# Latent attention: one bank for scores and one for transposed scores, values weighed in four 32-column strips

## What was changed

The probabilities of four heads are kept in four buffers, and `weigh` runs once for four heads: each head's matmul has a stationary of 32 columns and writes 32 partitions of its own; first those over the first 128 keys for all four heads, then those over the last 128. GpSimd, idle here before, places the values once per batch, instead of VectorE. The masks' matmuls cover the two diagonal blocks (256 columns) in place of all three (384). Scores have two banks of their own, and transposed scores two others, in place of both kinds alternating by unit. The matmuls of the two heads alternate. In the setup `ps_s[0]` became `ps_s` and `ps_s[1]` became `ps_st`, and this part of the diff is left out here.

```diff
@@ -1102,17 +1102,17 @@
         val = s.sb("val", [P, NT, H, HS + 1])
+        values = s.sb("values", [P, 2, H, ROW])
         qp = [s.sb(f"qp{k}", [P, T], F32R) for k in range(2)]
         kp = [s.sb(f"kp{k}", [P, T], F32R) for k in range(2)]
         q2 = [s.sb(f"q2{k}", [P, T], F32R) for k in range(2)]
         neg = [s.sb(f"neg{k}", [P, 2, 2]) for k in range(2)]
         mpad = [s.sb(f"mpad{k}", [P, 2, P], F32R) for k in range(2)]
-        prob = [s.sb(f"prob{k}", [P, 2, 3 * P]) for k in range(2)]
-        vpad = s.sb("vpad", [P, 2, H, P])
+        prob = [s.sb(f"prob{k}", [P, 2, 3 * P]) for k in range(4)]
         sumT = s.sb("sumT", [P, T])
         rcp = s.sb("rcp", [P, 2, GH])
         y = s.sb("y", [P, 2, GH, HS])
-        ps_s = [s.psum(f"s{k}", [P, 2, CH]) for k in range(2)]
+        ps_s, ps_st = s.psum("s", [P, 2, CH]), s.psum("st", [P, 2, CH])
         ps_q = [s.psum(f"q{k}", [P, CH]) for k in range(2)]
@@ -1137,7 +1137,7 @@
-        PEEL = 3
+        PEEL = 4
@@ -1165,7 +1165,18 @@
             nc.gpsimd.memset(zeros[:], 0.0).then_inc(zeros_set, 1)
-
+            nc.gpsimd.memset(values[:, :, :, HS + 1:], 0.0)
+            pool.wait_ge(started, 1)
+            pool.wait_ge(v_read, 4)
+            need, done = tools(pool)
+
+            def place(b):
+                need("pv_done", b * G)
+                done(nc.gpsimd.tensor_copy(values[:, :, :, 0:HS + 1], val[:, bass.ds(b * 2, 2), :, :]), "v_placed")
+
+            place(0)
+            with pool.Fori(1, B) as b:
+                place(b)
@@ -1222,16 +1233,19 @@
+            def diagonal(o):
+                return o[:, 0:3 * P].rearrange("p (c x) -> p c x", c=3)[:, 0:3:2, :]
+
             def scores(b, u):
                 g = u // 2
                 need("got_k", b * G + g + 1)
-                need("exp_done", b * U + u - 1)
-                for i in range(2):
-                    nc.tensor.matmul(ps_s[u % 2][:, i, 0:3 * P], identb[:], causal3[:], start=True, stop=False, skip_group_check=True)
-                for i in range(2):
-                    r = slice(ROW * (2 * (u % 2) + i), ROW * (2 * (u % 2) + i + 1))
-                    o = ps_s[u % 2][:, i, :]
+                need("max_ready", b * U + u)
+                heads = [(slice(ROW * (2 * (u % 2) + i), ROW * (2 * (u % 2) + i + 1)), ps_s[:, i, :]) for i in range(2)]
+                for r, o in heads:
+                    nc.tensor.matmul(diagonal(o), identb[:], diagonal(causal3), start=True, stop=False, skip_group_check=True)
+                for r, o in heads:
                     nc.tensor.matmul(o[:, 0:P], qp[g % 2][r, 0:P], kp[g % 2][r, 0:P], start=False, stop=False, skip_group_check=True)
+                for r, o in heads:
                     last = nc.tensor.matmul(o[:, P:3 * P], qp[g % 2][r, P:T], kp[g % 2][r, :], start=False, stop=True, skip_group_check=True)
@@ -1244,27 +1258,27 @@
                 need("q2_ready", b * U + u + 1)
-                for i in range(2):
-                    nc.tensor.matmul(ps_s[u % 2][:, i, 0:3 * P], identb[:], causal3T[:], start=True, stop=False, skip_group_check=True)
-                for i in range(2):
-                    r = slice(ROW * (2 * (u % 2) + i), ROW * (2 * (u % 2) + i + 1))
-                    o = ps_s[u % 2][:, i, :]
+                need("exp_done", b * U + u)
+                heads = [(slice(ROW * (2 * (u % 2) + i), ROW * (2 * (u % 2) + i + 1)), ps_st[:, i, :]) for i in range(2)]
+                for r, o in heads:
+                    nc.tensor.matmul(diagonal(o), identb[:], diagonal(causal3T), start=True, stop=False, skip_group_check=True)
+                for r, o in heads:
                     nc.tensor.matmul(o[:, 0:T], kp[g % 2][r, 0:P], q2[u % 2][r, :], start=False, stop=False, skip_group_check=True)
+                for r, o in heads:
                     last = nc.tensor.matmul(o[:, T:T + P], kp[g % 2][r, P:T], q2[u % 2][r, P:T], start=False, stop=True, skip_group_check=True)
                 done(last, "st_done")
-            def weigh(b, u):
-
-                need("exp_done", b * U + u + 1)
-                if u == 0:
-                    need("v_ready", b + 1)
-                if u % 2 == 0:
-                    need("sum_copied", b * G + u // 2)
-                for i in range(2):
-                    h = 2 * u + i
-                    first, final = h % GH == 0, h % GH == GH - 1
-                    nc.tensor.matmul(ps_o[:, 0:T], vpad[:, 0, h, :], prob[u % 2][:, i, 0:T], start=first, stop=False, skip_group_check=True)
-                    last = nc.tensor.matmul(ps_o[:, P:T], vpad[:, 1, h, :], prob[u % 2][:, i, T:T + P], start=False, stop=final, skip_group_check=True)
+            def weigh(b, g):
+
+                need("exp_done", b * U + 2 * g + 2)
+                need("sum_copied", b * G + g)
+                heads = [(ps_o[ROW * a:ROW * a + ROW], GH * g + a, prob[(2 * g + a // 2) % 4][:, a % 2, :]) for a in range(GH)]
+                if g == 0:
+                    need("v_placed", b + 1)
+                for o, h, p in heads:
+                    nc.tensor.matmul(o[:, 0:T], values[:, 0, h, :], p[:, 0:T], start=True, stop=False, skip_group_check=True)
+                for o, h, p in heads:
+                    last = nc.tensor.matmul(o[:, P:T], values[:, 1, h, :], p[:, T:T + P], start=False, stop=True, skip_group_check=True)
                 done(last, "pv_done")
@@ -1285,19 +1299,22 @@
                     rep(b + 1, 0)
-                if u % 2 and u >= 3:
-                    turn_back(b, (u - 3) // 2)
-                elif u == 1 and not first:
-                    turn_back(b - 1, G - 1)
-                if u:
-                    weigh(b, u - 1)
-                elif not first:
-                    weigh(b - 1, U - 1)
+                if u % 2:
+                    if u >= 3:
+                        weigh(b, (u - 3) // 2)
+                    elif not first:
+                        weigh(b - 1, G - 1)
+                else:
+                    if u >= 4:
+                        turn_back(b, u // 2 - 2)
+                    elif not first:
+                        turn_back(b - 1, G - 2 + u // 2)
             rep(0, 0)
             scores(0, 0)
             walk(pe, unit)
-            weigh(B - 1, U - 1)
+            turn_back(B - 1, G - 2)
+            weigh(B - 1, G - 1)
             turn_back(B - 1, G - 1)
@@ -1329,8 +1346,8 @@
                 need("st_done", n + 1)
-                need("pv_done", n - 1)
-                done(nc.scalar.activation(prob[u % 2][:], ps_s[u % 2][:, :, 0:3 * P], ACT.Exp, scale=SC), "exp_done")
+                need("pv_done", b * G + u // 2 - 1)
+                done(nc.scalar.activation(prob[u % 4][:], ps_st[:, :, 0:3 * P], ACT.Exp, scale=SC), "exp_done")
                 if u % 2 == 0 and u // 2 + 1 < G:
@@ -1346,7 +1363,6 @@
                 nc.vector.memset(mpad[k][:].bitcast(F32), 0.0)
-            nc.vector.memset(vpad[:], 0.0)
             nc.vector.tensor_copy(identr[:], ident[:])
@@ -1371,8 +1387,8 @@
                 need("m_added", n - 1)
-                done(nc.vector.tensor_reduce(neg[u % 2][:, 0, :], ps_s[u % 2][:, :, 0:P], AX_X, ALU.max, negate=True), "neg_done")
-                done(nc.vector.tensor_reduce(neg[u % 2][:, 1, :], ps_s[u % 2][:, :, P:3 * P], AX_X, ALU.max, negate=True), "neg_done")
+                done(nc.vector.tensor_reduce(neg[u % 2][:, 0, :], ps_s[:, :, 0:P], AX_X, ALU.max, negate=True), "neg_done")
+                done(nc.vector.tensor_reduce(neg[u % 2][:, 1, :], ps_s[:, :, P:3 * P], AX_X, ALU.max, negate=True), "neg_done")
                 need("neg_done", n * 3 + 2)
@@ -1380,16 +1396,8 @@
-            def place_values(b):
-                need("pv_done", b * U)
-                for a in range(GH):
-                    to = vpad[:].rearrange("p t (g a) c -> p t g a c", a=GH)[:, :, :, a, ROW * a:ROW * a + HS + 1]
-                    of = val[:, bass.ds(b * 2, 2), :, :].rearrange("p t (g a) e -> p t g a e", a=GH)[:, :, :, a, :]
-                    last = nc.vector.tensor_copy(to, of)
-                done(last, "v_ready")
-
             def copy_sums(b, g):
-                need("pv_done", b * U + 2 * g + 2)
+                need("pv_done", b * G + g + 1)
                 need("back_done", b * G + g)
@@ -1408,18 +1416,19 @@
                 maximum(b, u)
-                if u == 1:
-                    if not first:
-                        copy_sums(b - 1, G - 1)
-                    place_values(b)
-                elif u % 2:
-                    copy_sums(b, (u - 3) // 2)
-                elif u >= 4:
-                    normalise(b, (u - 4) // 2)
-                elif not first:
-                    normalise(b - 1, G - 2 + u // 2)
+                if u % 2:
+                    if u >= 5:
+                        normalise(b, (u - 5) // 2)
+                    elif not first:
+                        normalise(b - 1, G - 2 + (u - 1) // 2)
+                else:
+                    if u >= 4:
```

(26 more changed lines are left out.)

## What the kernel has to compute

```python
c_kv = x @ W_dkv.T
q = (x @ W_dq.T @ W_uq.T).reshape(B, T, nh, hs)
q_lat = jnp.einsum('bqhd,hdl->bhql', q, k_eff)
attn = jnp.einsum('bhql,bkl->bhqk', q_lat, c_kv) / sqrt(hs)
attn = jax.nn.softmax(jnp.where(causal[None, None], attn, -jnp.inf), axis=-1)
y_lat = jnp.einsum('bhqk,bkl->bhql', attn, c_kv)
y = jnp.einsum('bhql,hld->bqhd', y_lat, v_eff).reshape(B, T, C)
```

## The kernel as it stood

| what | us |
|---|---|
| median of 3 runs | 1118.08 (1114.75 to 1119.89) |
| profiled execution: its time | 1119.22 |
| profiled execution: its span | 1117.4 |
| TensorE (PE) busy in the span | 826.8 (74%) |
| VectorE (DVE) / ScalarE (ACT) busy | 581.9 / 419.4 |
| the 64 units | about 745 to 979 |
| in 749.8 to 974.0 (224.2): PE / DVE / ACT busy | 223.7 / 120.1 / 93.6 |
| DVE per unit: two maxima | 0.42 + 0.68 |
| DVE per unit: the two parts of the maximum | 0.17 + 0.17 |
| ACT per two units: copies of queries and keys | 0.37 + 0.48 |

### Its profile

How to read it: one execution, slowest core, us unless ns; L and a number is a source line. 1 busy time by engine, 2 the same in 40 slices (tenths; PEclk the granted TensorE clock), 3 DMA queues, 4 the chain that set the end, 5 groups by cost and what they waited for, 6 DMA issues and landing times. The chain is left out here.

```text
span 1117.4 us, 20696 instructions
## 1 busy us (share of the span) xinstructions
PE 826.8 (74%) x6848; PEld 641.8 (57%) x6849; DVE 581.9 (52%) x1379; ACT 419.4 (38%) x1162; POOL 285.5 (26%) x294
## 2 busy tenths in 40 slices
PE   1204768569997988979997655389999999952970
PEld 1202445348776767767786644247777777742970
DVE  4696454245553554534587664634555555570431
ACT  1002422145644553535455453233444444420430
POOL 0006537750110110111167774000000000005444
PEclk9556779879998999989999797589999999965895
DMA  2922315756666675675655431330000000001112
GB/s 55 397 115 71 118 59 145 188 180 197 181 176 217 201 199 167 193 230 153 172 142 147 126 91 35 124 136 1 0 0 0 0 0 0 1 3 55 48 50 73
DMA packets 87603, 124.14 MB, mean 111 GB/s; under 512 B 17752, under 2 KB 61408, under 8 KB 85984
## 3 DMA queue, kind: packets, MB, share of 16 engines
q1 hardware_dynamic: 68544, 95.29, 28.2%
q0 software_dynamic: 7168, 14.69, 4.5%
q10 hardware_dynamic: 11808, 13.11, 4.1%
HBM read 72.45 MB, written 50.59 MB: 110 GB/s over the span
## 5 line engine op out<-in xcount | busy, mean ns | idle before, releaser
L964 ACT ACTIVATE attn_sm<-attn_sm,attn_neg 128x128 f32<-128x128 f32 x256 | 99.5, 391 | 49.3 <-DVE attn_neg L1038 47.3
L347 POOL DMA_INDIRECT xs<-ln_xn,l_row x96 | 95.0, 990 | 53.9 <-issue 28.8
L1007 POOL TENSOR_TENSOR attn_sm<-attn_sm,attn_rc 128x512 f32<-128x512 f32 x34 | 35.3, 1039 | 285.7 <-DVE attn_rc L1042 285.7
L995 POOL DMA_INDIRECT ln_xn<-ys,l_row x96 | 93.8, 977 | 29.1 <-issue 22.7
L1496 POOL DMA_INDIRECT xs<-all_xn,all_slot x16 | 15.8, 989 | 290.8 <-DVE all_xn L1546 286.2
L1333 ACT ACTIVATE mla_prob<-mla_ps_s 128x768 f32<-128x768 f32 x64 | 51.9, 811 | 78.1 <-PE mla_ps_s L1253 78.1
L1266 PE MATMUL mla_ps_o<-mla_prob,mla_vpad 128*128 128x256 f32 x256 | 77.5, 385 | 0.0
L867 PE MATMUL attn_ps_a<-attn_we,attn_xT 128*128 128x128 f32 x320 | 48.1, 298 | 24.7 <-DMA attn_we<-in_picked 22.1
L1036 DVE TENSOR_TENSOR attn_sm<-attn_ps_s,l_masks 128x512 f32<-128x512 f32 x64 | 43.8, 684 | 35.5 <-PE attn_ps_s L893 35.5
L867 PEld LDWEIGHTS attn_ps_a<-attn_we,attn_xT 128*128 128x128 f32 x320 | 42.5, 205 | 32.6 <-issue 27.0
L1374 DVE TENSOR_REDUCE mla_neg<-mla_ps_s 128x2 f32<-128x256 f32 x64 | 27.2, 424 | 60.3 <-PE mla_ps_s L1235 59.7
(11 more groups left out here) (323 smaller groups left out, 2020.7 us busy)
## 6 DMA issues: line engine op xcount, KB each, us to landing
attn_we<-in_picked SPq DMA_DIRECT2D x160, 128.0 KB, 2.5
vrows<-attn_vb SPq DMA_DIRECT2D x64, 192.0 KB, 4.5
attn_v2s<-vrows SPq DMA_DIRECT2D x16, 768.0 KB
xs<-route_zeros SPq DMA_DIRECT2D x10, 1024.0 KB, 15.6
ys<-attn_yg SPq DMA_DIRECT2D x40, 256.0 KB, 3.1
attn_xg<-xs ACTq DMA_DIRECT2D x38, 256.0 KB, 3.2
all_pack<-in_pack SPq DMA_DIRECT2D x1, 4120.0 KB
attn_v2l<-vloc SPq DMA_DIRECT2D x32, 128.0 KB
```

The source lines that it names most:

```text
L347: pool.indirect_dma_start(out=xs, out_offset=bass.IndirectOffsetOnAxis(ap=row[:, q:q + 1], axis=0), in_=xn[:, q // PICKS, :], in_offset=No ...
L964: last = nc.scalar.activation(sm[n % 4][:, j, :], sm[n % 4][:, j, :], ACT.Exp, bias=neg[n % 4][:, j:j + 1], accum_out=tot[n % 4][:, j:j + 1])
L995: pool.indirect_dma_start(out=back[:, q % NT, :], out_offset=None, in_=ys, in_offset=bass.IndirectOffsetOnAxis(ap=row[:, n * K + k:n * K + ...
```

## Expected

It took TensorE's queue as the bound: about 5.2 us per two units, 5.3 with waits from the ScalarE chain, 1.86 less than before. Over 32 pairs that saves 60 us, giving 1059 us, between 1045 and 1079.

## Timing with the edit

Change in run time: +4.6%.

The changed kernel takes 1168.34 us (median of 4 runs, 1167.24 to 1173.21) against 1117.68 us before: 1.0463 times as long, 95% interval 1.0425 to 1.0502. It is slower by 51 us. The spans of the two profiled executions are 1117.4 and 1166.3 us.

The account below looks back on a forecast made before the run.

Parts of the forecast that it names:

- TensorE is the bound in this stage: In the 64 units, TensorE starts matmuls almost without pause; two units take 7.16 us, 229 us for all 64.
- The queue shrinks to 5.2 us per two units: TensorE's queue in the 64 units, 7.16 us per two units before, would come to about 5.2 us.
- Weighing four heads: On TensorE, the group's eight matmuls, 16 records at 68 ns, take about 1.1 us, saving 1.4 us per two units.
- The four sets of masks: Mask matmuls on two thirds of the columns: two take about 0.3 us for 0.43, saving 0.4 to 0.5 per two units.
- the alternated heads: Alternating the matmuls of the two heads may save 0.1 us more per two units.
- Waits for ScalarE add a little, to 5.3 us: The close ScalarE chain adds waits to TensorE's 5.2 us, giving 5.3 us per two units, 1.86 less than before.
- the chain through ScalarE: Transposed scores, exponential, copies of queries, keys and shifted queries, next transposed scores: about 4.9 us per two units.
- The way to a slower kernel that was named: Strips run serially, shape switches drain the array, queue near 7 us, single banks add 0.4 us: 1125 us; slower, chance 0.03.

## Afterwards

### Why the prediction was wrong

The prediction was 1059 us, and the kernel took 1168 us, where it took 1118 before. The change acts in a stage of 64 units, one for each batch and pair of heads. The main cause: TensorE's clock was granted at 0.50 (1.2 GHz) from about 744 us to the end of this stage, against 1.00 (2.4 GHz) in nearly all of it before the change, so that two units took 9.01 us instead of 7.16. The four executions of the changed kernel took 1167 to 1173 us, so this is no accident of one of them. The same loop at 1.00 takes 5.84 us: this was measured with 120 extra mask matmuls in its first five units and nothing changed afterwards (1080.4 us, one run), and with sixty the kernel took 1078.8 us (4 runs).

- **TensorE is the bound in this stage.** Right, before and after: it was busy for 98% of the stage in the changed kernel too, by the profile.
- **The queue shrinks to 5.2 us per two units, worked out from rows of before.** This is the step that failed. Every duration in that sum was read at the full clock, and the sum took the clock as given while it took work out of the loop. The runs showed the clock at 0.50 in its place, and 9.01 us. As durations at 1.00 the terms were good: without the wait of the next point, 5.84 less 0.58, the queue comes to 5.26 us. Weighing four heads came to 0.90 us for 2.46 (predicted 1.1; the 16 records come at 56 ns each, where it reckoned with 68); with the strips undone and the rest kept it took 2.64 us at the same clock. The four sets of masks save 0.11 us each, from 0.43 to 0.32 (predicted 0.4 to 0.5 for the four). Only the alternated heads brought nothing: the four score matmuls take 0.43 us in either order (predicted 0.1 less).
- **Waits for ScalarE add a little, to 5.3 us.** Mis-sized. At the full clock two units take 5.84 us, and in every second unit the masks start 0.86 us after the addition of the maximum instead of 0.28: 0.58 us of wait, ended by ScalarE's copy of the keys. The terms that the prediction lists for the chain through ScalarE add up to 4.5 us for two units, not to its 4.9. The prediction looked at the sum of the chain and not at what now stands in which unit: with all weighing in one of two units, the other has nothing to fill the time. With the strips undone this is seen at full width too: 7.55 us for two units and 1130.7 us for the kernel, 14 us slower than before at the full clock, although the masks are smaller. In that kernel the weighing of four heads also takes 0.18 us more than before (2.64 against 2.46); why is open.
- **The way to a slower kernel that was named.** The strips were to run one after another, with waits of 0.4 us from the single banks, and the time 1125 us. At the full clock the strips did the opposite: four strips of 256 columns take 0.46 us, where one full-width matmul of 256 columns takes 0.43. The sign came from elsewhere, the clock, which the prediction never mentioned.

What keeps the clock down is that strips took the place of the full-width weighing (128 columns). Before the change the clock also fell to 0.50 on entering the loop, and rose again at about 760 us, once weighing at full width had begun. With the strips alone undone it rises at about 764 us, behind the first weighing, which takes 4.63 us there at 0.50 and 1.43 us in strips; up to it both kernels issue the same. With the strips kept and masks, banks and the order of the heads undone it stays at 0.50 for the whole stage, and the kernel takes 1192.6 us (one run). It is not the strip shape as such: with the strips kept and the mask matmuls of every unit issued four times, the clock rose at about 770 us and the kernel took 1120.2 us. And it is not that the loop can't hold the full clock: after a burst of added full-width matmuls in the middle of the stage the clock went to 1.00 and stayed, two units going from 8.88 to 5.83 us with the same matmuls.

The Trainium skill, page "TensorE: Matmul & The Clock Gate", Part 1, says that the throttled state is the default and that activity releases it, with the two levels 1.2 and 2.4 GHz. That full-width matmuls added to the loop release it agrees with this. TensorE's busy share in the profile did not tell the two apart: it was 98% at 0.50 and 93% (164.0 of 176.0 us) at 1.00 in the same loop.

Not shown: why the loop holds either state, and what it is in the full-width weighing that lifts the clock where the strips don't. Every run kept the new schedule, with the weighing of four heads at once in every second unit; whether strips spread over the units would leave the clock down too is open. The stage's start, 3.0 us earlier in the profile, can't be put down to the change by one profile each: in the changed kernel and the six built on it, with the same work for TensorE up to there, it lay anywhere from 739.63 to 743.80 us (745.29 before).

### What to carry to other kernels

A duration read at one granted clock may not hold in a kernel with less TensorE work: read the clock of the stretch, and look where it was low in the kernel before and what followed when it rose, since that is the work the change may be taking away. Here the kernel before spent about 14 us at 0.50 at the head of the stage, and the full-width weighing that came before its recovery was what the strips replaced. Where a stage stays at 0.50 with a busy TensorE, a short burst of needless full-width matmuls at its head is a cheap test (here 1168 to 1079 us), and spreading fillers such as the weighing evenly over the units is worth trying once the queue is short. Spreading them was not tested; the wait of 0.58 us in every second unit is what it could win back.

### What the runs showed of the hardware

- One loop, one order of instructions, two clocks: 0.50 for 280 us (744 to 1024) with TensorE 98% busy, or 1.00 up to the last unit, depending only on whether a burst had lifted it or kept it up. In the middle the clock rose within the first burst, 26 mask matmuls lasting 4.81 us; at the start, with bursts of 14, it rose about when the first of them, 3.17 us long, ended.
- Four strips of 32 columns did overlap nearly in full on f32 matmuls of 256 columns (0.46 us for four, 1.83 for four of full width in the same order), and about half on those of 128 columns (0.44 for four, 0.81 for four of full width). So at 1.00 the eight records of four strips (two for each f32 matmul) take nearly the same time with twice the columns, 57 and 55 ns each. Together they took 0.90 us for 2.64, a factor of 2.9. The Trainium skill, page "TensorEngine Tiling (Array Packing)", section "Theoretical Speedup", gives up to four for 32 columns; the trace stays under that bound.
- Matmuls of 32 rows for two heads took 0.43 us for four in both orders, one head after the other and alternating.
